# Feed-forward attention scores from two float32r parts on two halves of the array, and projections in two pieces

### What does this kernel compute?

```
def _mha(q, k, v, wq, wk, wv, wo):          # H = 8 heads, dh = 16, everything float32
    qh = (q @ wq).reshape(B, S, H, dh)
    kh = (k @ wk).reshape(B, S, H, dh)
    vh = (v @ wv).reshape(B, S, H, dh)
    scores = jnp.einsum('bqhd,bkhd->bhqk', qh, kh) / jnp.sqrt(jnp.asarray(dh, q.dtype))
    attn = jax.nn.softmax(scores, axis=-1)
    ctx = jnp.einsum('bhqk,bkhd->bqhd', attn, vh).reshape(B, S, d)
    return ctx @ wo
...
for c in range(NUM_NOD):
    q = ew[c, 0] * (nodes[in_q] @ We[eq] + be[eq])
    k = ew[c, 1] * (nodes[in_k] @ We[ek] + be[ek])
    v = ew[c, 2] * (nodes[in_v] @ We[ev] + be[ev])
    o = _mha(q, k, v, Wq[c], Wk[c], Wv[c], Wo[c])
    nodes[c] = act_w[c] * o + q
```

### What was edited?

The scores are made from two parts of type float32r in place of three of bfloat16. A stack has 3 x 16 = 48 rows for a head (50 for T), in 4-byte elements, and heads alternate between partitions 0 and up (even heads) and 64 and up (odd heads). T's head lies 11 steps back, so an S matmul and the T matmul beside it read different halves of the partitions. Every part is stored in DRAM as float32; a stack is filled by 8 loads for a unit in place of 6, with DRAM rows of 2 KB in place of 1 KB. GpSimd makes two parts with 2 operations in place of 4. The maxima are turned and moved as float32r parts, 4 small DMAs in place of 3. The rows of ones are loaded by DMA where VectorE's memset wrote them. Projections and node outputs come in two pieces of 256 columns (two chunks of 128 tokens for the values) in place of three of about 171, each after the last chunk of a head step.

```diff
-PARTS = 3
-ROWS = 6 * DH
-Q_PARTS = (0, 1, 0, 1, 2, 0)
-K_PARTS = (0, 1, 2, 0, 0, 1)
+PARTS = 2
+ROWS = 3 * DH
+SIDE = P // 2
+Q_PARTS = (0, 0, 1)
+K_PARTS = (0, 1, 0)
...
-PIECES = ((0, 176), (176, 344), (344, 512))
+PIECES = ((0, 256), (256, 512))
...
-        arena = sb("arena", [P, 2 * RING * H * S], BF16)
+        with nc.sbuf_tensor("arena", [P, RING * H * S], F32) as arena:
+            pass
+        stacks = sb("stacks", [P, 2 * RING, H // 2, S])
+        stack_one = sb("stack_one", [H // 2 * C, P], F32R)
...
-        qparts, kparts = sb("qparts", [P, PARTS, S], BF16), sb("kparts", [P, PARTS, S], BF16)
+        qparts, kparts = sb("qparts", [P, PARTS, S], F32R), sb("kparts", [P, PARTS, S], F32R)
...
             return runs
 
-        STACK_LOADS = len(part_runs(Q_PARTS)) + len(part_runs(K_PARTS))
+        STACK_LOADS = 2 * (len(part_runs(Q_PARTS)) + len(part_runs(K_PARTS)))
+
+        def of_head(stack, h, rows, lo=0, hi=S):
+
+            return stack[h % 2 * SIDE:h % 2 * SIDE + rows, h // 2, lo:hi].bitcast(F32R)
+
         def node_at(i, lo=0, hi=S):
 
...
+                            row = side * SIDE + ROWS + j
+                            sp.dma_start(stack_q[r][row:row + 1, :, :], mrow[j * H + side:(j + 1) * H:2, :].bitcast(F32)).then_inc(m_in, 16)
 
                 def store_parts(u, r, i):
                     split, parts, stored = ((q_split, qparts, q_parts_st), (k_split, kparts, k_parts_st))[i]
                     sp.wait_ge(split, UNITS * f + u + 1)
-                    sp.dma_start(pd[r, i].rearrange("t d s -> d t s"), parts[:, :, :]).then_inc(stored, 16)
+                    sp.dma_start(pd[r, i].rearrange("t d s -> d t s"), parts[:, :, :].bitcast(F32)).then_inc(stored, 16)
 
                 def load_stacks(u, r):
...
@@ -524,10 +535,16 @@
                         if u:
                             sp.wait_ge(wo_full, 2 * B)
                             sp.wait_ge(w_turned, 4 * B)
+                    if isinstance(u, int) and u < RING:
+                        for row in (ROWS, ROWS + 1, SIDE + ROWS, SIDE + ROWS + 1):
+                            sp.dma_start(stack_k[r][row:row + 1, :, :].rearrange("p a (b c) -> p (a b) c", c=P),
+                                         stack_one[:, :].bitcast(F32)).then_inc(stack_ones, 16)
                     for i, stack, order in ((0, stack_q[r], Q_PARTS), (1, stack_k[r], K_PARTS)):
                         for at_part, part, n in part_runs(order):
-                            sp.dma_start(stack[at_part * DH:(at_part + n) * DH, :, :],
-                                         pd[r, i, part:part + n].rearrange("t (e h) s -> (t e) h s", h=H)).then_inc(stack_in, 16)
+                            for side in range(2):
+                                row = side * SIDE + at_part * DH
+                                sp.dma_start(stack[row:row + n * DH, :, :],
+                                             pd[r, i, part:part + n].rearrange("t (e a g) s -> g (t e) a s", a=H // 2, g=2)[side]).then_inc(stack_in, 16)
 
                 def store_sums(u, r):
                     U = UNITS * f + u
...
@@ -728,11 +746,7 @@
                         at_least(pool, m_full, U)
                         nc.gpsimd.tensor_tensor(mparts[:, :, 0, :], m, unit_m, ALU.mult).then_inc(pool_own, 1)
                         pool.wait_ge(pool_own, n + 1)
-                        nc.gpsimd.tensor_tensor(mrest[:, :, :], m, mparts[:, :, 0, :], ALU.subtract).then_inc(pool_own, 1)
-                        pool.wait_ge(pool_own, n + 2)
-                        nc.gpsimd.tensor_tensor(mparts[:, :, 1, :], mrest[:, :, :], unit_m, ALU.mult).then_inc(pool_own, 1)
-                        pool.wait_ge(pool_own, n + 3)
-                        nc.gpsimd.tensor_tensor(mparts[:, :, 2, :], mrest[:, :, :], mparts[:, :, 1, :],
+                        nc.gpsimd.tensor_tensor(mparts[:, :, 1, :], m, mparts[:, :, 0, :].bitcast(F32),
                                                 ALU.subtract).then_inc(m_split, 1)
                     if within and isinstance(v, int):
                         within(v)
...
@@ -743,12 +757,8 @@
                         pool.wait_ge(full, U + 1)
                         at_least(pool, stored, 16 * U)
                         nc.gpsimd.tensor_tensor(parts[:, 0, :], src, unit_s, ALU.mult).then_inc(pool_own, 1)
-                        pool.wait_ge(pool_own, n + 3 * i + 1)
-                        nc.gpsimd.tensor_tensor(src, src, parts[:, 0, :], ALU.subtract).then_inc(pool_own, 1)
-                        pool.wait_ge(pool_own, n + 3 * i + 2)
-                        nc.gpsimd.tensor_tensor(parts[:, 1, :], src, unit_s, ALU.mult).then_inc(pool_own, 1)
-                        pool.wait_ge(pool_own, n + 3 * i + 3)
-                        nc.gpsimd.tensor_tensor(parts[:, 2, :], src, parts[:, 1, :], ALU.subtract).then_inc(done, 1)
+                        pool.wait_ge(pool_own, n + i + 1)
+                        nc.gpsimd.tensor_tensor(parts[:, 1, :], src, parts[:, 0, :].bitcast(F32), ALU.subtract).then_inc(done, 1)
 
                     if live(v + AHEAD):
                         split(qh[:, :], qparts, qh_out, q_split, q_parts_st, 0)
...
@@ -975,7 +985,7 @@
                     if live(tu):
                         pe.wait_ge(exp_done, C * ((UNITS * f + tu) * H + th) + 1)
                     for c in range(C):
-                        last = mm(t_ring[0][0:PARTS * H, c * P:(c + 1) * P], mparts[:, c, :, :].rearrange("p t h -> p (t h)"), identb[:, :],
+                        last = mm(t_ring[0][0:PARTS * H, c * P:(c + 1) * P], mparts[:, c, :, :].rearrange("p t h -> p (t h)"), identr[:, :],
                                   start=True, stop=True)
                     last.then_inc(m_full, 1)
 
...
@@ -1061,36 +1071,36 @@
                             pe.wait_ge(stack_in, STACK_LOADS * 16 * (UNITS * f + v + 1))
                         tu, th, tr_ = back(v, h, T_LAG, r)
                         if live(tu) and th == 0:
-                            pe.wait_ge(m_in, 16 * PARTS * (UNITS * f + tu + 1))
+                            pe.wait_ge(m_in, 16 * 2 * PARTS * (UNITS * f + tu + 1))
                             if isinstance(tu, int) and tu < RING:
-                                pe.wait_ge(stack_ones, RING * f + tu + 1)
+                                pe.wait_ge(stack_ones, 64 * (RING * f + tu + 1))
                         for c in range(C):
                             if live(v):
                                 n = ((UNITS * f + v) * H + h) * C + c
                                 at_least(pe, s_free, n - S_BANKS + 1)
-                                mm(s_ring[((r * H + h) * C + c) % S_BANKS][:, :], stack_q[r][0:ROWS, h, c * P:(c + 1) * P],
-                                   stack_k[r][0:ROWS, h, :], start=True, stop=True).then_inc(s_full, 1)
+                                mm(s_ring[((r * H + h) * C + c) % S_BANKS][:, :], of_head(stack_q[r], h, ROWS, c * P, (c + 1) * P),
+                                   of_head(stack_k[r], h, ROWS), start=True, stop=True).then_inc(s_full, 1)
                             if live(tu):
                                 n = ((UNITS * f + tu) * H + th) * C + c
                                 at_least(pe, exp_done, n - T_BANKS + 1)
                                 if (h, c) == (1, 2) and live(v - 1):
                                     pe.wait_ge(m_out, UNITS * f + v)
-                                mm(t_ring[c % T_BANKS][:, :], stack_k[tr_][0:ROWS + PARTS, th, c * P:(c + 1) * P],
-                                   stack_q[tr_][0:ROWS + PARTS, th, :], start=True, stop=True).then_inc(t_full, 1)
+                                mm(t_ring[c % T_BANKS][:, :], of_head(stack_k[tr_], th, ROWS + PARTS, c * P, (c + 1) * P),
+                                   of_head(stack_q[tr_], th, ROWS + PARTS), start=True, stop=True).then_inc(t_full, 1)
                             if h % 2 and c == 1:
                                 values(v, r, h)
                             if (h, c) == (7, 3) and live(v - 3) and not (isinstance(v, int) and v == UNITS + 2):
                                 node(v - 3, r, 0)
                             if (h, c) == (0, 0) and isinstance(v, int) and v == UNITS + 3:
                                 node(v - 4, (r - 4) % RING, 0)
-                            if (h, c) in ((0, 1), (0, 3)) and live(v - 4):
-                                node(v - 4, (r - 4) % RING, 1 + c // 3)
-                            if (h, c) in ((1, 3), (2, 1), (2, 3)) and live(v + 2):
-                                project_q(v + 2, ((1, 3), (2, 1), (2, 3)).index((h, c)))
-                            if (h, c) in ((3, 3), (4, 1), (4, 3)) and live(v + 2):
-                                project_k(v + 2, ((3, 3), (4, 1), (4, 3)).index((h, c)))
-                            if (h, c) in ((5, 3), (6, 1), (6, 3)) and live(v + 1):
-                                project_v(v + 1, ((0,), (1, 2), (3,))[((5, 3), (6, 1), (6, 3)).index((h, c))])
```

(54 more changed lines are left out.)

### What did one profiled run look like?

The page is one execution under the profiler, slowest core; times in us unless marked ns, Lnnn a source line. Parts: engine busy times, 40 slices in busy tenths (PEclk is TensorE's granted clock), DMA queues, the critical chain, the costliest instruction groups (busy, mean ns, idle before and its releaser), DMA issues.

```text
span 3172.3 us, 71028 instructions
## 1 busy us (share of the span) xinstructions
PE 2903.2 (92%) x20799; PEld 1430.3 (45%) x20799; DVE 2417.1 (76%) x4401; ACT 2090.6 (66%) x4155; POOL 1538.9 (49%) x1714
## 2 busy tenths in 40 slices
PE   6759999999999999999666599999999999999993
PEld 4533444444444444443455334444444444444432
DVE  4558888888888888886476688888888888888852
ACT  2316777777777777776566367777777777777771
POOL 2134555555555555552576545555555555555515
PEclk9969999999999999999766699999999999999996
DMA  3134555555555555552011345555555555555522
GB/s 104 47 102 110 125 124 124 124 124 124 124 124 124 124 124 124 123 123 70 16 39 34 105 109 126 124 124 123 123 123 123 124 124 124 124 124 122 123 72 71
DMA packets 257430, 344.99 MB, mean 109 GB/s; under 512 B 63642, under 2 KB 208558, under 8 KB 238894
## 3 DMA queue, kind: packets, MB, share of 16 engines
q1 hardware_dynamic: 257326, 343.62, 45.0%
HBM read 220.25 MB, written 87.30 MB: 97 GB/s over the span
## 4 chain that ended last, share of the span: by engine, by line
PE 82%; POOL 5%; issue 4%; DVE 4%; ACT 2%; DMA 1%; SPq 1%; POOLq 0%; ACTq 0%; DVEq 0%
PE bank L1052 22%; PE bank L1071 22%; PE bank L1078 21%; PE bank L994 3%; PE bank L1014 3%; PE bank L1003 3%; PE bank L1028 3%; PE bank L1025 2%; DVE negm L1491 1%; POOL rstd L675 1%; ACT pt L1292 1%; POOL nodes L807 1%; PE bank L978 0%; SPq L456 0%; DVE arena L1528 0%
## 5 line engine op out<-in xcount | busy, mean ns | idle before, releaser
L1491 DVE TENSOR_REDUCE negm<-bank 128x1 f32<-128x512 f32 x3072 | 1906.7, 683 | 439.4 <-PE bank L1071 438.1
L1292 ACT ACTIVATE pt<-bank 128x512 f32<-128x512 f32 x3072 | 1667.7, 594 | 635.4 <-PE bank L1078 594.9
L1071 PE MATMUL bank<-arena 96*128 96x512 bf16 x3072 | 1180.6, 385 | 31.3 <-DVE negm L1491 26.6
L1078 PE MATMUL bank<-arena 99*128 99x512 bf16 x3072 | 1170.5, 382 | 11.0 <-ACT pt L1292 7.2
L1052 PE MATMUL bank<-pt,va 128*32 128x512 f32 x6144 | 768.2, 604 | 0.0
L745 POOL TENSOR_TENSOR qparts<-qh,unit 128x512 bf16<-128x512 f32 x96 | 99.9, 1041 | 985.9 <-ACT qh L1301 985.9
L1078 PEld LDWEIGHTS bank<-arena 99*128 99x128 bf16 x3072 | 297.7, 97 | 499.3 <-ACT pt L1292 378.4
L1071 PEld LDWEIGHTS bank<-arena 96*128 96x128 bf16 x3072 | 300.0, 98 | 471.1 <-issue 309.6
L1052 PEld LDWEIGHTS bank<-pt,va 128*32 128x32 f32 x6144 | 158.1, 109 | 291.7 <-issue 290.0
L758 POOL TENSOR_TENSOR o_low<-o_low,rcp_rows 128x512 f32<-128x512 f32 x96 | 122.8, 1279 | 97.7 <-DMA rcp_rows<-reciprocals_between 97.7
L994 PE MATMUL bank<-nodes,wqk 128*128 (+2 forms) x576 | 140.7, 329 | 16.3 <-DMA wqk<-projections 16.3
(11 more groups left out here) (169 smaller groups left out, 2799.9 us busy)
## 6 DMA issues: line engine op xcount, KB each, us to landing
arena<-parts_between SPq DMA_DIRECT2D x192, 384.0 KB, 5.6
arena<-parts_between SPq DMA_DIRECT2D x192, 256.0 KB, 5.9
parts_between<-qparts SPq DMA_DIRECT2D x96, 384.0 KB, 8.1
parts_between<-kparts SPq DMA_DIRECT2D x96, 384.0 KB, 2.5
xv<-nodes SPq DMA_DIRECT2D x102, 256.0 KB, 2.4
arena<-parts_between SPq DMA_DIRECT2D x192, 128.0 KB, 6.7
rcp_rows<-reciprocals_between SPq DMA_DIRECT2D x768, 32.0 KB, 1.8
wqk<-projections SPq DMA_DIRECT2D x96, 129.0 KB, 2.1
```

The lines of the kernel that those rows point to most:

```text
L1071: mm(s_ring[((r * H + h) * C + c) % S_BANKS][:, :], stack_q[r][0:ROWS, h, c * P:(c + 1) * P], stack_k[r][0:ROWS, h, :], start=True, stop=T ...
L1078: mm(t_ring[c % T_BANKS][:, :], stack_k[tr_][0:ROWS + PARTS, th, c * P:(c + 1) * P], stack_q[tr_][0:ROWS + PARTS, th, :], start=True, stop ...
L1292: nc.scalar.activation(pt[:, keep(c, tr_, th), :], t_ring[c % T_BANKS][:, :], ACT.Exp, scale=float(DH) ** -0.5).then_inc(exp_done, 1)
L1491: nc.vector.tensor_reduce(out=negm[:, r, c, h:h + 1], in_=s_ring[((r * H + h) * C + c) % S_BANKS][:, :], op=ALU.max, axis=AX.X, negate=Tru ...
```

### How long did it take before?

| | |
|---|---|
| Time, median of 3 | 3172.01 us |
| Profiled execution: time, span | 3174.11 us, 3172.3 us |
| Mean granted TensorE clock | 0.945 |
| Busy: PE / DVE / ACT / POOL | 92% / 76% / 66% / 49% |
| Chain that ended last: PE, of the span | 82% |
| of it, by line: values (L1052), S (L1071), T (L1078) | 22%, 22%, 21% |
| Busy time of S matmuls (L1071) and T matmuls (L1078) | 1180.6 and 1170.5 us, 3072 each |
| Busy time of VectorE's row maxima (L1491) | 1906.7 us, 3072, 683 ns each |
| DMA | 344.99 MB, mean 109 GB/s |

### Faster or slower?

The edit cost 4.5% of the run time.

The changed kernel took 3314.10 us (median of 4 runs, 3302.19 to 3322.54) against 3171.68 us for the kernel before: ratio 1.045, 95% interval [1.0413, 1.0486], slower. In the loop a unit now takes about 27.7 us (911 VectorE instructions in the 700 us from 700 us on, 36 in a unit) where it took 26.5 us (951); over 96 units that is 111 of the 142 us. The rest lies outside the steady part of the loop. At the start of each run of the graph, where TensorE makes almost only S tiles and so uses one half of the array at a time, the granted clock was 0.58 (206 to 260 us) and 0.50 (1855 to 1900 us), where the kernel before had 0.82 (206 to 260 and 1797 to 1850 us); what this cost was not measured alone. The mean granted clock is 0.929 against 0.945.

A forecast was written before the change was run, and what follows sets the result against it. TensorE was taken to bound the kernel at 26.5 us a unit; afterwards VectorE's 22.0 us plus 2.3 us of waits gives 24.3 us, saving about 210 us over 96 units: 2975 us, range 2860 to 3190 us.

The forecast's parts named there:

- TensorE bounds the kernel before: Inside the graph, TensorE is busy for all of a 300 us window at full clock; a unit takes about 26.5 us.
- Float32r streams like bfloat16 and the halves overlap: In the score matmuls, a pair of S and T costs 0.22 us in place of 0.44 us, 32 times a unit.
- TensorE's own work falls by 7 us a unit: In each unit, overlapping S and T matmuls cut TensorE's own work by 7 us, to about 19.5 us.
- 2.3 us a unit for waits, on top of a floor set by VectorE: VectorE's 22.0 us a unit is the next limit; refilling banks behind bursts and longer projection pieces brings it to 24.3 us.
- The pieces of projections keep their columns, so they save nothing in the sum: In TensorE's work per unit, the projection pieces keep their columns, so their saving is nothing.
- A float32r matmul in two passes, or a lighter load that lowers the granted clock: Rival: score pairs cost over 0.44 us; at 0.52 us, a unit takes 29 us, the kernel about 3420 us; slower: chance 0.18.
- GpSimd and DMA lie off the chain: Changes to GpSimd's and DMA's work lie off the chain; no size was given.

### Why was the prediction wrong?

The forecast was 2975 us, a gain of about 200 us; the kernel took 3314.10 us, a ratio of 1.045 [1.0413, 1.0486].

- **TensorE bounds the kernel before: right.** It was busy 300.00 of 300 us, and the score matmuls, direct (S) and transposed (T), were over half of its chain.
- **Float32r streams like bfloat16 and the halves overlap: right.** With no matmul beside it on the other half, a 512-column float32r matmul held TensorE 0.24 us; a pair on two halves, behind another pair, 0.23 us. With S and T put on the same half the kernel took 4135.92 us, part of it through a granted clock of 0.88 in the loop.
- **TensorE's own work falls by 7 us a unit: wrong in size, and the first half of the main cause.** It counted every pair of S and T at 0.22 us and projections as unchanged. A pair costs about that, 0.23 us, only behind another pair. The scores stand in 12 groups a unit between the projections and the bursts of value matmuls, and the first pair of each costs 0.42 us; 32 x 0.23 + 12 x 0.2 is 9.8 us, 4.9 us under the 14.7 us of before. A projection piece of 256 columns takes 0.63 us where it took 0.43 us among full-height matmuls, so projections and node output rose from 4.5 to 5.9 us a unit. Together TensorE's work fell by some 3.5 us, half of the 7 us. The reason for the larger part is the passage between the scores' 64-row tiles and the full-height matmuls (128 rows): with bfloat16 scores on the halves a piece still took 0.63 us, and with projections contracted over 64 rows 0.43 us. The rest is float32r's weight load, 189 ns against 98 ns, exposed where no matmul runs in front of it; with the scores read as bfloat16 from the same stacks the kernel took 3166.25 us.
- **2.3 us a unit for waits, on top of a floor set by VectorE: wrong, and the other half of the main cause.** The prediction set the floor by VectorE's busy time over a whole unit, 22.0 us, and allowed 2.3 us of idle time for refilling the banks behind bursts and longer pieces. VectorE was idle 134 us of the 700 us from 700 us on, 5.3 us a unit. TensorE runs its list in order, with three S and two T banks, and the change moved the projection piece that stood in the middle of every even head step to its end. The step's four pairs of S and T in a row then ask for four tiles in 1.1 us, while ScalarE needs 0.54 us for each; the step took 2.13 us, four times a unit, so 4.0 us a unit went to waits. With the exponentials over half of the columns (0.34 us a tile) the kernel took 3169.76 us, 144 us less, and the step still took 1.78 us, mostly because S then waited for VectorE to empty its banks.
- **"The pieces of projections keep their columns, so they save nothing in the sum": true of saving, but it put the cost of their place at nothing.** Put alone into the kernel before, the two pieces at the ends of head steps made it 3260.24 us, ratio 1.0256 [1.0239, 1.0273]: the even step grew from 1.76 to 2.00 us. That is over half of the measured loss, with no float32r and no halves in it. The changed kernel with the old three pieces put back took 3288.31 us: there the same waits were partly replaced by more passages, so the two halves of the cause don't simply add.
- **A float32r matmul in two passes, or a lighter load that lowers the granted clock: not in the loop.** Its steady part ran at a granted clock of 1.00 (350 to 1300 us and 2000 to 3100 us), and no score matmul took two passes. The clock was lower at the edges, as at the start of each run of the graph, where S runs almost alone: 0.58 and 0.50 against 0.82 before.
- **GpSimd and DMA lie off the chain: right.** GpSimd's busy time fell from 1538.9 to 1097.1 us and DMA traffic rose from 344.99 to 371.13 MB, and neither is in the chain of the loop.

Main cause, as a sum over one unit: most of what the halves gain is lost again to waits for the score banks, and the passages between tile heights around the projections cost more than what is left. Scores and their waits took 14.7 us before and take 8 groups of 0.66 us and 4 even steps of 2.13 us now, 13.8 us, so an overlap that halves a pair's cost brought 0.9 us; the projections' passages took 1.4 us, the turned maxima and bursts some 0.3 us. That is about 0.8 us, and 1.1 to 1.2 us was measured; the shares of the chain of the kernel before add up to 101%, which would be 0.3 us of the difference. The times 3166.25, 3169.76 and 4135.92 us are one run each.

### What carries over to other kernels?

In this kernel matmuls that overlap on parts of the array saved time only inside a run of their own kind; count the groups and price the first matmul of each, and the first one behind it, from a row. When an in-order engine gets faster, its floor is not the busy time of the next engine but what that engine does within each stretch that the banks can't buffer. Small pieces of other work between two dependent tiles can be nearly free, since they fill a wait: a piece of 0.29 us in the middle of the even step left no wait in the chain, and with the pieces at the ends the step had 0.24 us of waits.

### What did the runs show of the hardware?

- A passage from 64-row tiles to full-height matmuls cost about 0.2 us and the way back about 0.1 us; a float32r weight load of 128 columns took 186 to 189 ns against 97 to 98 ns for bfloat16, and cost nothing only behind a running matmul.
- Where score matmuls ran with one half of the array idle at a time, the granted clock was low although TensorE was busy almost without a break: 0.88 over 300 us with S and T on the same half, with stretches such as 0.54 over 6 us, and 0.50 over the first 45 us of the second run of the graph in the changed kernel, where S ran almost alone (0.50 is the lower of the two levels, 1.2 GHz of 2.4 GHz). It came with the halves and not with the type: with the scores read as bfloat16 on the halves that stretch had 0.52, with full-height scores 0.71 and more. With both halves in use it was 1.00 from 2000 to 3100 us. Busy time in the profile didn't tell these apart: 300.00 of 300 us with S and T on the same half, and the same in the kernel before, at 1.00.
